# Attention of one group placed between the distance sets of the next, with PSUM in halves and three D slots

## The chip, the cores and the metric

One core of one Trainium2 chip. The metric is device microseconds of one launch. The kernel before took 714.55 us (median of three runs, 711.11 to 714.73).

## The reference

The input is 16 sequences of 256 frames by 64 channels. Three parts follow one another: a depthwise convolution with stride 2 (128 tokens remain), a norm over a whole sequence and a PReLU; an attention whose logits are L1 distances; and a mixture of six experts, of which each token uses two.

```python
h = tok(x)                               # [16, 128, 64]
h = h + attn(layernorm(h))
h = h + ffn(layernorm(h))

def attn(x):                             # 8 heads, width 64
    q, vf, vb = split(x @ wqv_w.T + wqv_b)
    k = x[:, :, None, :] * wk
    a[b,s,t,h] = -sum_w |q[b,s,h,w] - k[b,t,h,w]| / 8
    a = softmax over s, with one more logit of 0
    o = (einsum(a, vf) + einsum(a transposed, vb)).sum(heads)
    y = (o * sigmoid(1.702 * o)) @ fanin_w.T + fanin_b
    return x + y
```

The cost is in the distances: 16 x 8 x 128 x 128 sums over 64 differences. A distance is written as a sum of relu(q - k), taken by VectorE and ScalarE, a sum over the width that TensorE makes with a vector of |wk| as weights, and a linear part.

## The kernel before, in words

The sequences are worked on in eight groups of two (`NG`, `BG`). For one group the distances are made in 16 sets. For a set, eight pieces of 128 x 1024 are written into one half of the tile `D` (`relu_piece`, L386 on VectorE for five of them, L385 on ScalarE for three), each with one column of `neg_x` as its shift, and TensorE adds them into the four banks 0 to 3 of PSUM with 32 small products of 32 output rows each (`distances`, L1013; a float32 product shows as two instructions, so a set is x64). Their weights are a `window` of 32 columns that GpSimd copies out of `hot` for each set (L305). `half_free`, `dve_half` and `act_half` hand the two halves of `D` back and forth. For groups 1 to 6 the sets stand in register loops (`Fori`), two sets to a turn; groups 0 and 7 are written out, because the preparation of groups 1 to 7 and the second norm and the router of groups 0 to 6 are placed between their sets.

When a group's sets are done, `attention(G)` follows as a stage of its own on each engine:

- TensorE projects the next group's queries (`project_q`, L989), the row sums for the linear part (`sum_opening`, L996), and this group's V (a product of 64 rows by 512 columns at L1036, with the bias as a bf16 product at L1033 ahead of each). It transposes A (L1048), mixes (L1063: 32 products of A and of its transpose with V), and opens the next group's sums with eight bf16 products (`start_distances`, L1003).
- ScalarE takes 16 exponentials out of PSUM with their sums (L463), copies half of V (L469) and the transposed A (L474).
- VectorE scales the next queries into the only tile `qn` (L686), normalises A (L715, L717, L721), copies the other half of V (L726), splits the opening into bf16 parts (L704), writes the first two sets' pieces of the next group, and copies the output (L734).
- GpSimd copies the group's x out of `XT` (L337, L339) and finishes the split (L298).

The PSUM banks set this order: 0 to 3 hold the distances and are free only when the exponentials have read them, 4 to 7 hold queries and V in turn.

```python
LOADS = ((0, 1), (1, 2), (2, 4), (4, NG))
EARLY = (slice(0, BG), slice(BG, NB))
LATE = (slice(0, NB - BG), slice(NB - BG, NB))
```

`EARLY` are the parts in which the convolution and the first norm are made (group 0, then the other seven, 896 elements a partition), `LATE` the parts of the second norm and the router (groups 0 to 6, then 7). At the end the experts run in 12 units (two halves of the groups by six experts, 512 columns each): `first_layer` L1120, `first_relu` L539, the routing weights spread over partitions L1129, `second_layer` L1132, `second_relu` L546, `weigh` L809, `third_layer` L1143, and `finish` L815.

Of the kernel before, what the change touches and what calls it, by code (L numbers as in the profile page):

```python
# [20 lines left out]
NJ = 32 // 2  # L21
HEADS_PER_BANK = 512 // GC
# [5 lines left out]
GH = NG // 2  # L28

EARLY = (slice(0, BG), slice(BG, NB))
LATE = (slice(0, NB - BG), slice(NB - BG, NB))
PARTS = 3
PART_ROWS = (0, 64, 96)
CK = PARTS * BG * NE

# [17 lines left out]
for _name, _n in [("conv_b", NB // 2 * C), ("gamma", C), ("beta", C), ("alpha", C), ("fan_b", C),  # L55
                  ("rb2", NE), ("lower", NE * NE), ("bv", 2 * NH * C)]:
    ROWS[_name] = (_at, _at + _n)
    _at += _n
NROWS = _at


def build(nc, x_t, cols, cols2, rows, out):
    with ExitStack() as ctx:
        def sb(name, shape):
            return ctx.enter_context(nc.sbuf_tensor(name, shape, F32))
# [3 lines left out]


        const = [sb("const", [P, NCOLS]), sb("const2", [P, NCOLS2])]
        row = sb("row", [P, NROWS])
        xc = sb("xc", [P, NG, X_ROWS])
        conv = sb("conv", [P, TAPS, P])
        pick_b = ctx.enter_context(nc.sbuf_tensor("pick_b", [P, NE * P], BF16))
        part_b = ctx.enter_context(nc.sbuf_tensor("part_b", [P, NB * NE], BF16))
        cwT_b = ctx.enter_context(nc.sbuf_tensor("cwT_b", [P, NG, T], BF16))
        h = sb("h", [P, NB, C])
        base = sb("base", [P, NB, C])
        xn2x = sb("xn2x", [P, NB, 2, C])  # L80
        tmp = sb("tmp", [P, NB, C])
# [4 lines left out]
        ones = sb("ones", [P, P])  # L86
        XT = sb("XT", [P, NB, T])
        x_now = sb("x_now", [P, BG, T])
        x_next = sb("x_next", [P, BG, T])
        neg_x = sb("neg_x", [P, NB, NJ, TQ])  # L90
# [5 lines left out]


        sum_wq = sb("sum_wq", [P, P])
        sum_bq = sb("sum_bq", [P, P])
        sum_b = sb("sum_b", [P, 1])  # L100
        sum_q = sb("sum_q", [P, 4])
        half_sgn = sb("half_sgn", [P, 4, C])
        rest = sb("rest", [P, GC])
        bv_parts = ctx.enter_context(nc.sbuf_tensor("bv_parts", [P, 2 * NH * C], BF16))
        bv_rest = sb("bv_rest", [P, 2 * NH * C])
        opening = ctx.enter_context(nc.sbuf_tensor("opening", [P, GC], BF16))
        head_row = ctx.enter_context(nc.sbuf_tensor("head_row", [P, NH, P], BF16))
        hot = sb("hot", [P, NH, 62])
        window = sb("window", [P, 2, NH, 32])
        qn = sb("qn", [P, NH, BG, T])  # L110
        D = sb("D", [P, 2, TQ, NH * GC])
# [6 lines left out]
        OT = sb("OT", [P, NG, T])  # L118
        ps = ctx.enter_context(nc.psum_tensor("ps", [P, 8, 512], F32))
        R = ps[:, 0:4, :].rearrange("p k (h n) -> p (k h) n", n=GC)  # L120
# [5 lines left out]
        QV_AT = COLS["wq"][1]  # L126
        BV_AT = ROWS["bv"][0]
        AT_BANK = 2
        XT_BANK, XT_BANKS = (6, 4), 4

        FAN_BANK, X2T_BANK, RH_BANK, CWT_BANK = (4, 7), (6, 7), (4, 7), (2, 7)

        def conv_psum(n):

            return ps[:, 4, 0:BG * C] if n == 0 else ps[:, 0:2, :].rearrange("p k n -> p (k n)")[:, 0:(NB - BG) * C]

        def late_psum(n, banks):
            k = banks[n]
            return ps[:, k, 0:BG * C] if n else ps[:, k:k + 2, :].rearrange("p k n -> p (k n)")[:, 0:(NB - BG) * C]

# [4 lines left out]
        def size(b):  # L145
            return b.stop - b.start

        def groups(b):

            return range(b.start // BG, b.stop // BG)  # L150

        def gsl(b):

            return slice(b.start // BG, b.stop // BG)

        def unit(n):

            return slice(n * GH, (n + 1) * GH)

        def halves(b):  # L160

# [105 lines left out]
        def _(pool):  # L267
# [74 lines left out]
            for k in range(2, NHALF):  # L342
                windows(0, k // 2, (k % 2,))
                if k == 9:
                    root(1, 2)
# [949 lines left out]
```

## Time and profile before

| what | value |
|---|---|
| median of three runs | 714.55 us (711.11 to 714.73) |
| profiled execution, first to last instruction | 713.4 us |
| its mean granted TensorE clock | 0.981 of full speed |
| busy: TensorE, VectorE, ScalarE, GpSimd | 655.8, 585.6, 520.0, 106.0 us |
| instructions | 23098 |
| moved by DMA | 5.45 MB |

The profile is of one execution. Its span leaves out what lies ahead of the first instruction and behind the last; no other time of that execution is given, so the span is set beside the median of the runs. Busy times of TensorE are modelled at their ends: two rows may overlap by some 0.2 us, so a spacing of starts tells more than a length. The trace shows six groups that repeat (1 to 6), a first group with preparation in it, a last one with the second norm in it, and the experts.

### The profile page before, as it was taken

To read this page: it belongs to the slowest core of one execution; us is meant where nothing else is said; L and a number is where in the kernel's file an instruction comes from. 1 tells how busy PE (TensorE), PEld (TensorE's weight loads), DVE (VectorE), ACT (ScalarE), POOL (GpSimd) and SP (SyncE) were. 2 spreads that over 40 slices of the span, in tenths; PEclk is the share of its full clock that TensorE was granted. 3 is DMA by queue.
4 is the path that set the end of the run, shared out by engine and by line. 5 is a ranking of instruction groups with operands and counts; after the bars stand their busy time and mean duration, and the time that the engine had idled before them with its cause. 6 is when DMAs were issued, how large, how long until landed. Compare 5 with 4: busy or idle time off the path is not lost.

```text
span 713.4 us, 23098 instructions
## 1 busy us (share of the span) xinstructions
PE 655.8 (92%) x9502; PEld 425.1 (60%) x9502; DVE 585.6 (82%) x931; ACT 520.0 (73%) x746; POOL 106.0 (15%) x172
## 2 busy tenths in 40 slices
PE   5698889999999999999999999999999999899997
PEld 5455555666566665666566656665666656554654
DVE  5899985899689979899699969996999699996342
ACT  4277753888678868888688858886788678876542
POOL 3322530111021101110101011100201021210000
PEclk9689998999999999999999999999999999999999
DMA  6000000000000000000000000000000000000001
GB/s 252 1 2 2 2 1 1 2 0 0 0 1 0 0 0 0 0 0 0 0 0 0 0 0 0 0 0 0 0 0 0 0 1 2 2 2 2 1 0 31
DMA packets 3407, 5.45 MB, mean 8 GB/s; under 512 B 2224, under 2 KB 2608, under 8 KB 3248
## 3 DMA queue, kind: packets, MB, share of 16 engines
q1 hardware_dynamic: 2944, 3.42, 1.4%
q10 hardware_dynamic: 432, 1.59, 0.6%
q8 instruction: 23, 0.38, 0.2%
q14 instruction: 8, 0.07, 0.0%
HBM read 4.49 MB, written 0.52 MB: 7 GB/s over the span
## 4 chain that ended last, share of the span: by engine, by line
PE 49%; DVE 32%; ACT 8%; issue 7%; DVEq 2%; DMA 1%; POOL 1%; ACTq 0%; SPq 0%; POOLq 0%
PE ps L1013 34%; DVE D L386 25%; ACT A L463 5%; PE ps L1063 3%; DVE A L721 2%; DVEq L386 2%; PE ps L1132 2%; ACT D L385 2%; PE ps L1143 1%; PE ps L1120 1%; DVE V L726 1%; DMA xc<-x_t 1%; PE ps L955 1%; PE ps L1003 1%; PE ps L989 1%
## 5 line engine op out<-in xcount | busy, mean ns | idle before, releaser
L1013 PE MATMUL ps<-D,window 128*32 128x256 f32 x8192 | 461.2, 382 | 35.4 <-DVE D L386 23.3
L386 DVE TENSOR_SCALAR D<-qn,neg_x 128x1024 f32<-128x1024 f32 x640 | 453.1, 779 | 32.3 <-PE ps L1013 31.9
L385 ACT ACTIVATE D<-qn,neg_x 128x1024 f32<-128x1024 f32 x384 | 412.6, 1145 | 69.6 <-PE ps L1013 60.7
L1013 PEld LDWEIGHTS ps<-D,window 128*32 128x32 f32 x8192 | 300.2, 110 | 193.2 <-issue 74.8
L305 POOL COPY window<-hot 128x256 f32 (+1 forms) x114 | 56.1, 492 | 396.5 <-PE ps L1013 396.4
L463 ACT ACTIVATE A<-ps,neg_xw 128x128 f32<-128x128 f32 x128 | 44.9, 402 | 31.2 <-PE ps L1013 31.2
L686 DVE TENSOR_SCALAR qn<-ps,const,inv_wk 128x256 f32<-128x256 f32 x64 | 29.8, 538 | 31.5 <-PE ps L989 31.5
L1036 PE MATMUL ps<-const,x_now 64*128 64x512 f32 x64 | 36.0, 642 | 0.0
L463 ACT ACTIVATION_READ_ACCUMULATOR A<-ps,neg_xw 128x1 f32 x128 | 31.0, 242 | 0.0
L469 ACT ACTIVATE V<-ps 128x1024 f32<-128x1024 f32 x8 | 8.3, 1038 | 25.7 <-PE ps L1036 25.7
L809 DVE TENSOR_TENSOR D<-D,ps 128x512 f32<-128x512 f32 x12 | 8.2, 687 | 21.8 <-ACT D L546 21.8
L1063 PE MATMUL ps<-AT,V 128*64 128x128 f32 x256 | 25.5, 276 | 0.2 <-ACT AT L474 0.2
L1063 PE MATMUL ps<-A,V 128*64 128x128 f32 x256 | 25.1, 273 | 0.0
L337 POOL COPY x_now<-XT 128x256 f32 (+1 forms) x8 | 6.1, 756 | 115.5 <-PE ps L1036 114.8
L721 DVE TENSOR_TENSOR A<-A,rden 128x512 f32<-128x512 f32 x32 | 21.8, 723 | 0.3
L1048 PEld LDWEIGHTS ps<-const,A 128*128 128x128 f32 x128 | 13.7, 141 | 9.9 <-DVE A L721 5.0
L1048 PE MATMUL ps<-const,A 128*128 128x128 f32 x128 | 17.5, 280 | 1.9 <-DVE A L721 1.1
L474 ACT ACTIVATE AT<-ps 128x512 f32<-128x512 f32 x32 | 16.7, 613 | 2.3 <-PE ps L1048 2.3
L280 POOL TENSOR_TENSOR small<-small,minus_half 128x2 f32<-128x2 f32 (+1 forms) x6 | 11.9, 1984 | 40.9 <-DVE small L655 33.1
L1033 PEld LDWEIGHTS ps<-bv_parts,head_row 128*128 128x128 bf16 x32 | 3.1, 97 | 24.2 <-issue 18.6
L1063 PEld LDWEIGHTS ps<-AT,V 128*64 128x64 f32 x256 | 15.9, 137 | 1.7 <-issue 1.7
L1063 PEld LDWEIGHTS ps<-A,V 128*64 128x64 f32 x256 | 16.4, 137 | 0.0
(150 smaller groups left out, 359.8 us busy)
## 6 DMA issues: line engine op xcount, KB each, us to landing
const<-cols SPq DMA_DIRECT2D x1, 1708.5 KB, 12.2
const<-cols ACTq DMA_DIRECT2D x1, 640.0 KB, 7.1
xc<-x_t SPq DMA_DIRECT2D x1, 520.0 KB, 8.9
row<-rows ACTq DMA_DIRECT2D x1, 512.0 KB, 8.3
out<-D SPq DMA_DIRECT2D x2, 256.0 KB, 2.6
row<-rows ACTq DMA_DIRECT2D x1, 405.0 KB, 4.8
xc<-x_t SPq DMA_DIRECT2D x2, 130.0 KB, 7.3
xc<-x_t SPq DMA_DIRECT2D x1, 260.0 KB, 8.4
```

Of the source, the lines that this page charges most:

```text
L305: nc.gpsimd.tensor_copy(window[:, half, :, :], hot[:, :, bass.ds(J * -4 + (30 - 2 * half), 32)]).then_inc(win_ready, 1)
L385: return nc.scalar.activation(dst, qn[:, :, b, :], ACT.Relu, bias=minus_x)
L386: return nc.vector.tensor_scalar(dst, qn[:, :, b, :], minus_x, 0.0, ALU.add, ALU.max)
L463: e = nc.scalar.activation(A[:, hd, b, :], R[:, hd, b * T:(b + 1) * T], ACT.Exp, scale=-0.25, bias=flat(neg_xw[:])[:, bass.ds(G * (BG * NH ...
L474: nc.scalar.activation(AT[:, 2 * k:2 * k + 2, :, :], ps[:, AT_BANK + k, :].rearrange("p (h b t) -> p h b t", h=2, b=BG), ACT.Copy).then_in ...
L686: ins = nc.vector.tensor_scalar(qn[:, hd, :, :], ps[:, 4 + 2 * turn + bank, k * GC:(k + 1) * GC].rearrange("p (b t) -> p b t", b=BG), cst( ...
L721: nc.vector.tensor_tensor(A[:, hs, :, :], A[:, hs, :, :], rden[:, hs, :].unsqueeze(3).to_broadcast([P, HEADS_PER_BANK, BG, T]), ALU.mult). ...
L1013: ins = nc.tensor.matmul(R[32 * g:32 * g + 32, hd, :], window[:, half, hd, :], D[:, half, g, hd * GC:(hd + 1) * GC], start=False, stop=Fal ...
L1036: ins = nc.tensor.matmul(ps[:, 4 + 2 * b + half, :], x_now[rows, b, :], wv[rows, :], start=False, stop=True, skip_group_check=True)
L1048: ins = nc.tensor.transpose(ps[:, AT_BANK + k, n * T:(n + 1) * T], A[:, 2 * k + n // 2, n % 2, :], ident)
L1063: ins = nc.tensor.matmul(ps[C * b:C * b + C, 6, 0:T], V[:, b, d, hd * C:(hd + 1) * C], (AT, A)[d][:, hd, b, :], start=(hd == 0 and d == 0) ...
L1132: nc.tensor.matmul(ps[:, 2 + u % 2, :], cst("w2")[:, e * P:(e + 1) * P], H1[:, u % 2, :], start=True, stop=True).then_inc(h2_psum, 1)
```

## The change

Every engine's list of instructions is written out in full, one loop in Python over groups `S` and sets `k`, without register loops. Between the sets of group S stand the exponentials, the normalisation, the transposes and the mixing of group S - 1, the projection of the queries of group S + 1 and of V for group S. It has these parts:

- PSUM is used in halves: banks 0 to 3 hold the distances of even groups and 4 to 7 those of odd ones (`acc`), and the other half serves as work space (`side`).
- `D` has three slots instead of two halves, counted over all 128 sets; `qn` is double (the second lies in the convolution's input tile `xc`).
- The weights of the distance products are read from `hot` directly, without windows. `XT` is read directly too, without `x_now` and `x_next`.
- The linear part is eight float32 products a group with `lin_w` (`linear_part`) instead of the sum in bf16 parts; its constant goes into `weigh_x`. The bias of V is added by VectorE while it reads V out of PSUM (`save_v`), no longer by a product, and ScalarE copies no part of V.
- `EARLY` has four parts and `LATE` two (groups 0 to 5, then 6 and 7). Group 1 is prepared before the first set. The residual is made by VectorE instead of GpSimd.
- The experts run in three chunks (groups 0 to 3, 4 and 5, 6 and 7) and so in 18 units, six of 512 columns and twelve of 256; the spread weights have one bank, not two.

```diff
-NJ = 32 // 2
+SETS = 16
+SLOTS = 3
-EARLY = (slice(0, BG), slice(BG, NB))
-LATE = (slice(0, NB - BG), slice(NB - BG, NB))
+EARLY = (slice(0, 2), slice(2, 4), slice(4, 10), slice(10, 16))
+LATE = (slice(0, 12), slice(12, 16))
+CHUNKS = ((0, 4), (4, 6), (6, 8))
...
-        D = sb("D", [P, 2, TQ, NH * GC])
+        D = sb("D", [P, SLOTS, TQ, NH * GC])
...
+        qn = (qn0[:], xc_flat[:, 0:NH * GC].rearrange("p (h b t) -> p h b t", h=NH, b=BG))
+        def acc(G):
+            return 4 * (G % 2)
+        def side(S, j=0):
+            return acc(S + 1) + j
+        def R(G):
+            return ps[:, acc(G):acc(G) + 4, :].rearrange("p k (h n) -> p (k h) n", n=GC)
...
 # ScalarE
+            def pieces(S, k):
+                n = S * SETS + k
+                if k == 0:
+                    act.wait_ge(q_ready, 2 * S + 2)
+                    act.wait_ge(neg_x_ready[n_of(S)], 2)
+                if n >= SLOTS:
+                    act.wait_ge(set_free, n - SLOTS + 1)
+                for g, b in ACT_PIECES:
+                    piece = relu_piece(nc.scalar, S, k, g, b)
+                piece.then_inc(act_set, 1)
...
+            for S in range(NG):
+                for k in range(SETS):
+                    pieces(S, k)
...
+                        if k in (1, 3, 5, 7):
+                            exps(S - 1, k // 2)
+                        if k in (6, 8, 10, 12):
+                            save_at(S - 1, k // 2 - 3)
...
 # VectorE
+            def save_v(G, b, bank, order):
+                if G:
+                    dve.wait_ge(o_done, G)
+                dve.wait_ge(bv_loaded, 16)
+                dve.wait_ge(vp_ready, 2 * G + order + 1)
+                for half in range(2):
+                    ins = nc.vector.tensor_tensor(V[:, b, half, :], ps[:, bank[half], :],
+                                                  rw("bv")[:, 512 * half:512 * half + 512], ALU.add)
+                ins.then_inc(v_ready, 1)
...
+                    if S == 0:
+                        if k == 0:
+                            conv_sum(2)
+                            negate_x(1)
+                        if k == 1:
+                            conv_centre(2)
+                            save_xw(1)
...
+                    else:
+                        if k in (2, 4, 6, 8):
+                            normalise(S - 1, k // 2 - 1)
+                        if k == 10 and S + 1 < NG:
+                            save_q(S + 1, 0, side(S, 1))
+                        if k == 12 and S + 1 < NG:
+                            save_q(S + 1, 1, side(S, 1))
+                        if k == 13:
+                            save_o(S - 1)
+                        if k == (14, 12)[S + 1 == NG]:
+                            save_v(S, 1, (side(S, 1), side(S, 2)), 0)
+                        if k == 15:
+                            save_v(S, 0, (side(S, 0), side(S, 3)), 1)
...
+            second_scale(0)
+            for j in range(2):
+                normalise(NG - 1, j)
             router_in(0)
+            for j in range(2, 4):
+                normalise(NG - 1, j)
             router_out(0)
...
 # TensorE
+            def project_v(G, b, bank):
+                for half in range(2):
+                    rows = slice(C * half, C * half + C)
+                    ins = nc.tensor.matmul(ps[:, bank[half], :], XT[rows, BG * G + b, :], wv[rows, :],
+                                           start=True, stop=True, skip_group_check=True)
+                ins.then_inc(vp_ready, 1)
+            def linear_part(G):
+                for m in range(4):
+                    for i in range(2):
+                        rows = slice(C * i, C * i + C)
+                        ins = nc.tensor.matmul(R(G)[:, 4 * i + m, :], lin_w[rows, m, :], XT[rows, BG * G:BG * G + BG, :],
+                                               start=(m % 2 == 0), stop=False, skip_group_check=True)
+            def distances(S, k):
+                n = S * SETS + k
+                pe.wait_ge(dve_set, n + 1)
+                pe.wait_ge(act_set, n + 1)
+                at = 2 * (SETS - 1 - k)
+                for hd in range(NH):
+                    for g in range(TQ):
+                        ins = nc.tensor.matmul(R(S)[32 * g:32 * g + 32, hd, :], hot[:, hd, at:at + 32],
+                                               D[:, n % SLOTS, g, hd * GC:(hd + 1) * GC], start=False,
+                                               stop=(k == SETS - 1), skip_group_check=True, tile_position=(0, 32 * g))
+                ins.then_inc(set_free, 1)
...
+            for S in range(NG):
+                for k in range(SETS):
+                    distances(S, k)
+                    if S == 0:
+                        if k == 0:
+                            pe.wait_ge(q_ready, 2)
+                            transpose_x(1)
+                            sum_tokens(2, 0)
+                        if k == 1:
+                            weigh_x(1)
...
+                        if k in (2, 4, 6, 8):
+                            transpose_a(S - 1, k // 2 - 1)
+                        if k in (5, 7, 9, 11):
+                            mix(S - 1, (k - 5) // 2)
+                        if S + 1 < NG:
+                            if k == 8:
+                                pe.wait_ge(at_ready, 4 * (S - 1) + 3)
+                                project_q(S + 1, 0, side(S, 1))
+                            if k == 10:
+                                pe.wait_ge(q_ready, 2 * (S + 1) + 1)
+                                project_q(S + 1, 1, side(S, 1))
+                            if k == 12:
+                                pe.wait_ge(q_ready, 2 * (S + 1) + 2)
+                                project_v(S, 1, (side(S, 1), side(S, 2)))
+                        if k == 13:
+                            pe.wait_ge(o_saved, S)
+                            pe.wait_ge(at_ready, 4 * S)
+                            project_v(S, 0, (side(S, 0), side(S, 3)))
...
+                if S == 1:
+                    pe.wait_ge(v_ready, 4)
+                    weigh_x(3)
+                    pe.wait_ge(xw_ready[3], 1)
+                if S + 1 < NG:
+                    pe.wait_ge(v_ready, 2 * S + 2)
+                    linear_part(S + 1)
...
+            def spread_weights(u):
+                if u >= 1:
+                    pe.wait_ge(h2c_ready, u)
...
+            for u in range(1, len(UNITS) + 1):
+                if u < len(UNITS):
+                    second_layer(u)
+                    spread_weights(u)
+                if u + 1 < len(UNITS):
+                    first_layer(u + 1)
+                third_layer(u - 1)
```

After group 7's last set TensorE transposes the second norm of groups 0 to 5 (`transpose_x2(0)`), makes their router and the attention of group 7, and goes on to the units. In group 7 itself VectorE has `gated(0)` after set 1, `add_residual(0)` after set 10 and the norm after sets 11 and 14; TensorE has `project_y(0)` after set 8.

## Rows read from the trace of the kernel before

**Rows 1.** The page, parts 1 and 2: busy time by engine, and the granted clock.

```profile
PE 655.8 (92%) x9502; PEld 425.1 (60%) x9502; DVE 585.6 (82%) x931; ACT 520.0 (73%) x746; POOL 106.0 (15%) x172
...
PEclk9689998999999999999999999999999999999999
```

**Rows 2.** Timeline of the loop of distances in group 2: start, length, instruction, count, idle before.

```profile
218.12 6.59 ACT L385 ACTIVATE D<-qn,neg_x 128x1024 f32<-128x1024 f32 x6 [0.98 <-PE ps L1013]
...
218.14 6.98 DVE L386 TENSOR_SCALAR D<-qn,neg_x 128x1024 f32<-128x1024 f32 x10 [0.58 <-PE ps L1013]
...
221.77 7.11 PE L1013 MATMUL ps<-D,window 128*32 128x256 f32 x128 [0.45 <-DVE D L386]
```

**Rows 3.** Timeline of TensorE between the distances of groups 2 and 3.

```profile
266.62 2.00 PE L989 MATMUL ps<-x_next,const 64*128 64x256 f32 x16
...
268.55 0.70 PE L996 MATMUL ps<-x_next,sum_wq 128*128 128x256 f32 x2
...
270.07 1.12 PE L1036 MATMUL ps<-const,x_now 64*128 64x512 f32 x2
...
275.25 2.35 PE L1048 MATMUL ps<-const,A 128*128 128x128 f32 x16
...
277.54 0.44 PE L1063 MATMUL ps<-AT,V 128*64 128x128 f32 x4
...
281.19 1.05 PE L1003 MATMUL ps<-opening,head_row 128*128 128x256 bf16 x8
...
282.16 2.58 PE L1013 MATMUL ps<-D,window 128*32 128x256 f32 x44
```

**Rows 4.** Timeline of the last group, whose code has no loop.

```profile
592.22 3.66 PE L1013 MATMUL ps<-D,window 128*32 128x256 f32 x64 [0.67 <-ACT D L385]
...
595.81 1.83 PE L1077 MATMUL ps<-const,tmp 128*128 128x128 f32 x14
...
597.57 7.11 PE L1013 MATMUL ps<-D,window 128*32 128x256 f32 x128
...
610.64 6.84 DVE L386 TENSOR_SCALAR D<-qn,neg_x 128x1024 f32<-128x1024 f32 x10
```

**Rows 5.** Groups of instructions by form on VectorE: count, busy us, mean ns, idle before.

```profile
L686 DVE TENSOR_SCALAR qn<-ps,const,inv_wk 128x256 f32<-128x256 f32 x64 | 29.8, 538 | 31.5 <-PE ps L989 31.5
...
L721 DVE TENSOR_TENSOR A<-A,rden 128x512 f32<-128x512 f32 x32 | 21.8, 723 | 0.3
...
L809 DVE TENSOR_TENSOR D<-D,ps 128x512 f32<-128x512 f32 x12 | 8.2, 687 | 21.8 <-ACT D L546 21.8
...
L589 DVE TENSOR_REDUCE small<-h 128x14 f32<-128x896 f32 x3 | 3.2, 1077 | 0.0
```

**Rows 6.** Windows: us, busy and instructions by engine, granted clock, DMA.

```profile
91.00:97.00 6.00, 6.00 (x72) 3.99 (x69) 3.81 (x6) 0.11 (x1) 0.69 (x2) 0.72 0.00 0
...
226.00:309.00 83.00, 78.76 (x1277) 51.36 (x1272) 72.05 (x109) 66.87 (x93) 9.86 (x22) 1.00 0.00 0
```

**Rows 7.** Timeline of group 0: VectorE's first distance pieces, and an idle of TensorE.

```profile
32.56 3.41 DVE L386 TENSOR_SCALAR D<-qn,neg_x 128x1024 f32<-128x1024 f32 x5
...
90.88 5.35 PE L1013 MATMUL ps<-D,window 128*32 128x256 f32 x64 [3.06 <-issue]
```

**Rows 8.** Timeline from the last set of distances to the last VectorE instruction.

```profile
649.20 3.66 PE L1013 MATMUL ps<-D,window 128*32 128x256 f32 x64
...
671.16 0.68 DVE L809 TENSOR_TENSOR D<-D,ps 128x512 f32<-128x512 f32 x1
...
702.35 1.02 PE L1120 MATMUL ps<-xc,const 128*128 128x512 f32 x2
...
703.30 0.39 PE L1129 MATMUL ps<-cwT_b,pick_b 36*128 36x512 bf16 x1
...
703.41 0.69 ACT L539 ACTIVATE D<-ps,const 128x512 f32<-128x512 f32 x1 [1.06 <-PE ps L1120]
...
709.71 0.69 DVE L815 TENSOR_TENSOR D<-h,ps 128x512 f32<-128x512 f32 x1 [1.25 <-PE ps L1143]
```

More of the change, by code:

```diff
@@ L143, in rw @@
             return row[:, a:b]
[L145 to L160, printed above, removed]
-            m = b.start + (size(b) + 1) // 2
-            return slice(b.start, m), slice(m, b.stop)
-        def flat(ap):
-            return ap.rearrange("p a b -> p (a b)")
+        QV_AT = COLS["wq"][1]
+        BV_AT = ROWS["bv"][0]
         ident = cst("ident")
@@ L246, in build, with n_of @@
-        UNITS = [(n, e) for n in range(2) for e in range(NE)]
+        UNITS = [(c, e) for c in range(len(CHUNKS)) for e in range(NE)]
+        CHUNK_PART, Y_BANK = (0, 0, 1), (6, 7, 4)
+        def n_of(G):
+            return next(n for n, b in enumerate(EARLY) if b.start <= BG * G < b.stop)
         block = ctx.enter_context(nc.Block())
@@ L552, in _ @@
+            exps(NG - 1, 0)
+            save_x2t(0)
+            exps(NG - 1, 1)
+            router_hidden(0)
+            exps(NG - 1, 2)
+            exps(NG - 1, 3)
+            router_exp(0, 1)
+            first_relu(0)
+            router_exp(0, 2)
+            for j in range(4):
+                save_at(NG - 1, j)
+            first_relu(1)
+            second_relu(0)
+            save_cwt(0)
+            for u in range(1, len(UNITS)):
                 if u + 1 < len(UNITS):
@@ L1019, in attention @@
[L1019 to L1030 removed]
+                pe.wait_ge(xt_ready[n], 1)
@@ L1067, in attention @@
-                ins.then_inc(o_done, 1)
-                if not last:
-                    pe.wait_ge(e_ready, G * BANKS + BANKS)
-                    start_distances(G + 1)
+                        ins = nc.tensor.matmul(ps[:, bank + half, k * GC:(k + 1) * GC], wq[rows, 2 * turn + k, :],
+                                               XT[rows, BG * G:BG * G + BG, :], start=(k == 0), stop=True,
+                                               skip_group_check=True)
+                ins.then_inc(qp_ready, 1)
@@ new lines, in _ @@
+            pe.wait_ge(v_ready, 2 * NG)
+            transpose_x2(0)
+            router_first(0)
+            for j in range(4):
+                transpose_a(NG - 1, j)
+                if j == 1:
+                    router_second(0)
+                if j == 2:
+                    first_layer(0)
+            for j in range(4):
+                mix(NG - 1, j)
+            pe.wait_ge(rh_ready[0], 1)
+            first_layer(1)
+            second_layer(0)
+            pe.wait_ge(at_ready, 4 * NG)
```

1181 lines of the change are left out of this document (543 added, 638 removed).

## The prediction, made before any run of the changed kernel

> **What bounds the kernel now.** I read the page first. TensorE (PE) is busy 92% of the span at full clock almost throughout, VectorE (DVE) 82%, ScalarE (ACT) 73% [rows 1]. That reads like a PE bound, but one busy share covers two kinds of stretch, so next came the timeline of a steady group. Inside the loop of distances a pair of sets lasts 7.56 us on every engine, the spacing of its rows: DVE works 6.98 and waits 0.58 for PE, PE works 7.11 and waits 0.45 for DVE, ACT works 6.59 and waits 0.97 [rows 2]. With two halves of D, each engine stops once a pair for the other. Eight pairs make some 60 us. Then, from 266.62 to 282.16, 15.5 us pass in which PE does no distances: query projection, V, transposes, the mixing products, the opening [rows 3]. A group is 60.0 + 15.5 = 75.5 us. In those 15.5 us DVE and ACT make only one set pair ahead, so the work of three engines there lies end to end. That is where a reordering can gain; the loop's own 0.45 a pair is the smaller part.
>
> **The change in a steady group.** Each engine now has one list per group: 16 sets with everything else between them. I sum each engine's list, since with three slots an engine may be two sets ahead of another.
>
> PE. One set lasts 3.66 us and two 7.11 [rows 2, 4], so a further set adds 3.45: 16 x 3.45 = 55.2. Query projection: 266.62 to 268.5, 1.9. The same row prices linear_part, also eight products of 64 rows by 256 columns: 1.9 (the sum_opening product, the eight bf16 openings and their split are gone). V: one product of 512 columns lasts 1.12, so one of 256 would take over 0.5, yet eight of those take 1.9, 0.24 each: two row halves run side by side. Without the bias product between them the V halves can too, so two pairs at 1.05: 2.1 (serial: 4.2). Transposes 275.25 to 277.54: 2.3. Mixing 277.54 to 281.19: 3.65 [rows 3]. Sum 67.05.
> Interleaving adds changes of shape. In the last group a set followed by another product holds PE 3.59 instead of 3.45 (592.22 to 595.81), and after the product two sets again take 7.11 [rows 4]: 0.14 per insertion. There are 12 insertion points in a group (after sets 2, 4 to 13 and 15): 1.7. PE's group: **68.7**. The Trainium skill, TensorEngine Tiling, Key Properties, says that switching the tiling mode drains the engine, which speaks against this interleaving; the trace agrees that there is a cost and puts it at 0.14, and a larger drain is rival 3.
> Bounds: nothing for the switch and 1.9 for V gives 66.9; twice the switch and serial V gives 72.5.
>
> DVE. Ten pieces in straight code take 6.84 [rows 4], against 6.98 in the register loop: 16 x 3.42 = 54.7. Queries 29.8 us for 64, so 3.7 a group; four products with the reciprocal at 0.68, 2.7, with eight tiny operations that follow one another at 0.22, 1.8; V now four additions out of PSUM at 0.68, 2.7; output copy 0.3 [rows 5]. Sum **65.9**.
> ACT. Busy 66.87 in 83 us of the steady stretch [rows 6], so 60.9 in 75.5; it loses its V copy and the opening's: under 60. POOL's windows, x copies and splits vanish.
>
> So PE binds, with DVE 2.8 us under it. I walked one group by these numbers for each wait: the exponentials wait for the last set, 1.4 us of them before each ACT set; the first mixing product after set 5 wants an AT copy that is 2 us old; the query projection after set 8 wants the third AT copy, done about 0.2 us before; linear_part wants V read out, which DVE has done by the last set when it is a set ahead. None ends last. Gain 6.8 us a group for groups 3 to 6.
>
> **Groups 0 to 2.** DVE starts pieces at 32.6 [rows 7]. Four 896-element operations (1.08 each) leave the stretch ahead of it, about fourteen of 128 and two of 384 enter; from the rows of 512 and 896 elements (0.687, 1.077) [rows 5] an operation costs 0.17 us plus 1.02 ns an element, so that is a wash, and the opening's subtractions go: start 31.5. DVE's list in group 0: 54.7 for sets plus 19.0 of normalisation, residual, projections and V for groups 0 and 1. But two waits enter: negate_x(1) stands behind set 0's pieces and needs a transpose that PE has behind distances(0, 0); save_xw(1) stands behind pieces 1 and needs weigh_x(1) behind distances(0, 1). Set 0 ends near 39.8, negation done 41.6, pieces 1 at 45.0, PE idle over 4 us. After an idle of 3.06 us the next set took 5.35 instead of 3.66 at a mean granted clock of 0.72 [rows 6, 7], so set 1 ends at 50.3 and DVE goes on at about 51.5, 11.3 us later than its own work asks. The Trainium skill, TensorE: Matmul & The Clock Gate, the table Why this matters, asks for no such gaps; the row agrees. DVE then enters group 1 at 31.5 + 54.7 + 19.0 + 11.3 = 116.5, PE finishes group 0 at 118.7.
> Group 1 on PE: 68.7 plus six input transposes 1.5, weigh_x(2) 1.8, losses 1.3: ends 192. DVE's 70.9 is hidden. Group 2 opens with weigh_x(3) and with PE waiting for save_xw(3), two sets and a negation down DVE's list: 4.2 us together; it ends at 192 + 68.7 + 4.2 = 265.
>
> **Groups 3 to 7.** 4 x 68.7 = 274.8. Group 7 has no next queries, but project_y(0) 1.5 and linear_part before it: 68.1. Last set ends at 265 + 274.8 + 68.1 = 607.9 (before: 652.9 [rows 8]).
>
> **After the last set.** Before, weigh(0) ends 19.0 after the last set (671.84 against 652.86), and the rest takes 41.6 [rows 8]: 60.5. After: the second norm's transposes, router and top-2 of groups 0 to 5 now lie here, behind exponentials: x2 copied at +2.4, router hidden +4.9, logits +7.1, router_out +10.1 to +16.8, copies +19.3, weigh(0) ends +20.5. Then 18 units, not 12. With one bank for the spread weights, spread(u) waits for weigh(u-1), and first_layer, first_relu(u+1), second_relu(u) and weigh(u) follow one another. For 512 columns: spread 0.32, first 1.02, two relus 0.63 + 0.69, weigh 0.69, waits 0.12: 3.47 [rows 8], where PE's own list is 0.95 + 0.32 + 0.96 + 0.9 = 3.13. For 256 columns, by the 0.17 + 1.02n form and half the products: 2.04. Four units of 3.47, one of 2.7, twelve of 2.04: 41.1. Exposed besides: router_out(1) 3.0, the router after unit 5 1.0, the rest 0.6. Then last product 0.6, finish 0.4, store as before 3.0 (709.71 + 0.69 to 713.4). Sum 20.5 + 41.1 + 4.6 + 4.0 = 70.2: **9.7 us slower** than before.
>
> **Sum.** 607.9 + 70.2 = 678.1 us of span. The profiled span is 713.4 and the median 714.55, 1.15 above it, so 679.
>
> **The rivals.** 1. The hand-offs survive: three lists of 69, 66 and 60 us keep catching each other and a set loses the 0.22 us it loses now. For six groups 16 x 0.22 x 6 = 21: 700. For it: query projection has 0.2 us of margin. Against: one more slot.
> 2. Cheap end: switches hidden, V side by side, PE 66.9, group 0 stalls half: 679 - 11 - 6 = 662. For it: LDWEIGHTS waits of "issue" kind cost nothing in the loop.
> 3. Slower: shape switches. 12 a group, some 96 in all; they decide once each costs 0.37 + 0.14 = 0.51 us. At 0.75 us the time is 679 + 96 x 0.61 = 738. Against: the switch rows show 0.14 going out and nothing coming back.
> 4. No change: DVE less than a set ahead at the group's end, so that linear_part waits for V and the next group starts as late as now. It would take 36 / 8 = 4.5 us a group: 715. Against: DVE's 2.8 us of slack.
>
> **How the numbers follow.** Forecast 0.55 (its own range 667 to 692), rival 1 0.18, rival 2 0.15, rival 3 0.08, rival 4 0.04. The first three are faster, 0.88; about 0.5%, 3.6 us, is what a measurement of this kernel tells from no change. Rival 4 splits 0.03 same and 0.01 slower, with rival 3 0.09 slower. Range 655 to 702: PE's group from 66.9 to 72.5 and the cheap and hand-off cases.
>
> **What would show it.** Steady groups 68 to 69 us apart; PE idle there under 1 us a group; DVE's ten pieces 6.8; sets 0 and 1 separated by about 5 us with a low clock after them; V pairs about 1.05; last set near 608; 512-column units 3.5 us apart and 256-column ones 2.0. Wrong if PE waits for DVE in the middle of steady groups, or if a set after an insertion takes well over 3.6.

## The result and the profile after

The changed kernel took 702.5 us (median of four runs, 701.48 to 704.44), beside 714.14 us for the kernel before (711.11 to 714.73). The ratio is 0.985, with a 95% interval of 0.982 to 0.988: faster beyond the noise, but by less than 2%, and by 11.6 us where 35 were forecast. The time lies 0.5 us above the range.

The profiled execution took 703.12 us, and its span is 701.3. The page, busy time and the slices:

```profile
span 701.3 us, 21265 instructions
PE 656.2 (94%) x9564; PEld 392.2 (56%) x9564; DVE 573.1 (82%) x1031; ACT 500.9 (71%) x742; POOL 15.7 (2%) x20
PE   5668879999999999999999999999999999979887
PEclk9878999999999999999999999999999999976989
```

Set beside [rows 1], the middle is fuller and the ends are thinner: TensorE (PE) is at 9 from the seventh slice to the 35th, and its granted clock falls in the first slices and in the last five. GpSimd's 106 us fell to 15.7; little could come of that, as GpSimd made up 1% of the chain that ended last in the kernel before.

**The steady groups** did what was forecast. The windows of groups 3 and 4 (us, busy and instructions by engine, clock, DMA) answer to [rows 6]:

```profile
268.50:338.00 69.50, 69.50 (x1148) 40.55 (x1146) 63.71 (x107) 58.49 (x85) 0.00 (x0) 1.00 0.01 2
338.00:407.50 69.50, 69.50 (x1148) 40.56 (x1146) 63.71 (x107) 58.49 (x85) 0.00 (x0) 1.00 0.01 2
```

TensorE has no idle at all, VectorE (DVE) 5.8 us, ScalarE (ACT) 11.0. A group repeats every 69.5 us, against 75.5 before. The timeline of TensorE inside a group, which takes the place of the separate stage in [rows 3]:

```profile
288.08 3.66 PE L988 MATMUL ps<-D,hot 128*32 128x256 f32 x64
291.67 0.44 PE L1008 MATMUL ps<-AT,V 128*64 128x128 f32 x4
...
292.69 3.66 PE L988 MATMUL ps<-D,hot 128*32 128x256 f32 x64
296.29 0.66 PE L996 MATMUL ps<-const,A 128*128 128x128 f32 x4
296.87 3.66 PE L988 MATMUL ps<-D,hot 128*32 128x256 f32 x64
```

From the start of one set to the start of the next it takes 4.61 us over a quarter of the mixing (288.08 to 292.69), 4.18 over a quarter of the transposes (292.69 to 296.87), and 3.45 over nothing.

**Group 0** has the two forecast stalls, here in TensorE's timeline:

```profile
35.30 4.07 PE L988 MATMUL ps<-D,hot 128*32 128x256 f32 x64
39.30 0.44 PE L943 MATMUL ps<-const,xn2x 128*128 128x128 f32 x2
39.57 0.28 PE L936 MATMUL ps<-small,ones 128*128 128x6 f32 x2
44.25 6.39 PE L988 MATMUL ps<-D,hot 128*32 128x256 f32 x64 [4.40 <-DVE D L295]
...
54.99 5.28 PE L988 MATMUL ps<-D,hot 128*32 128x256 f32 x48 [3.58 <-DVE D L295]
```

The first three sets start 8.95 and 10.74 us apart, and after each idle stretch a set takes over 6 us in place of 3.66: 6.39, and 6.14 for the third, of which this view, ending at 60, holds only 48 of 64 instructions. Group 0 ends at 121.7.

**After the last set** (it ends at 615.5; before 652.9, [rows 8]) the span runs on for 85.8 us, where the kernel before needed 60.5 and the forecast said 70.2. The two windows up to and behind the first `weigh`:

```profile
615.50:640.20 24.70, 18.53 (x119) 12.93 (x117) 11.42 (x36) 13.16 (x45) 0.00 (x0) 0.79 0.00 1
640.20:701.30 61.10, 51.57 (x208) 31.93 (x207) 16.83 (x51) 18.38 (x41) 1.01 (x1) 0.86 0.04 9
```

The same two stretches of the kernel before:

```profile
652.86:672.00 19.14, 17.95 (x114) 9.37 (x113) 10.90 (x29) 13.43 (x45) 0.00 (x0) 1.00 0.01 2
672.00:713.00 41.00, 36.61 (x167) 20.88 (x166) 13.15 (x38) 15.19 (x27) 0.70 (x1) 1.00 0.06 14
```

The column before the last two is the granted clock. Before, TensorE was busy for 94% of the first window and kept its full clock; the V products and the first expert layer filled the time in which the exponentials ran. After, V is done earlier, the second norm's transposes and the router of groups 0 to 5 stand here instead, TensorE is busy for 75%, with three waits of 1.5 to 1.9 us, and it is granted 0.79. No run moved V back, so which of the two made the waits is not shown. Its timeline:

```profile
617.84 1.50 PE L1036 MATMUL ps<-XT,const 128*64 128x512 f32 x4 [1.52 <-ACT XT L363]
...
624.34 1.11 PE L996 MATMUL ps<-const,A 128*128 128x128 f32 x4 [1.87 <-DVE A L623]
...
628.67 0.69 PE L1008 MATMUL ps<-AT,V 128*64 128x128 f32 x4 [0.66 <-ACT AT L346]
629.12 0.67 PE L1008 MATMUL ps<-A,V 128*64 128x128 f32 x4
...
638.97 0.37 PE L1080 MATMUL ps<-cwT_b,pick_b 36*128 36x512 bf16 x1 [1.68 <-ACT xn2x L382]
...
640.87 2.07 PE L1061 MATMUL ps<-XT,const 128*128 128x512 f32 x2
...
651.22 1.05 PE L1093 MATMUL ps<-const,D 128*128 128x128 f32 x8
```

Rows of four mixing instructions (two float32 products) start 0.43 us apart where they started 0.22 apart in the loop, and a first layer lasts 2.07 where 1.13 is its time at full clock. The mixing took 6.0 us (628.67 to 634.65) against the 3.65 of [rows 3]. The granted clock stood at half from 623.3 to 633.5, from 640.3 to 650.5, and once more for 6.8 us from 677.9.

### The profile page after: what moved, and what is told of

The parts are those of the page before. It is cut to its first block and busy times, and to the rows that moved or that the text cites. A ratio compares the mean times of both kernels' runs of the same rounds, so it can differ in the third digit from the quotient of the medians.

```text
span 701.3 us, 21265 instructions
## 1 busy us (share of the span) xinstructions
PE 656.2 (94%) x9564; PEld 392.2 (56%) x9564; DVE 573.1 (82%) x1031; ACT 500.9 (71%) x742; POOL 15.7 (2%) x20
## 5 line engine op out<-in xcount | busy, mean ns | idle before, releaser
L988 PE MATMUL ps<-D,hot 128*32 128x256 f32 x8192 | 470.4, 385 | 15.5 <-DVE D L295 10.1
L988 PEld LDWEIGHTS ps<-D,hot 128*32 128x32 f32 x8192 | 258.6, 111 | 210.8 <-issue 30.8
L294 ACT ACTIVATE D<-xc,neg_x 128x1024 f32<-128x1024 f32 x192 | 206.7, 1151 | 43.5 <-PE ps L988 43.5
L294 ACT ACTIVATE D<-qn,neg_x 128x1024 f32<-128x1024 f32 x192 | 205.6, 1149 | 36.4 <-PE ps L988 29.2
L295 DVE TENSOR_SCALAR D<-qn,neg_x 128x1024 f32<-128x1024 f32 x320 | 216.5, 746 | 4.2 <-PE ps L988 3.7
L295 DVE TENSOR_SCALAR D<-xc,neg_x 128x1024 f32<-128x1024 f32 x320 | 216.2, 746 | 3.2 <-PE ps L988 3.0
L638 DVE TENSOR_TENSOR V<-ps,row 128x512 f32<-128x512 f32 x32 | 20.6, 685 | 7.9 <-PE ps L1008 4.1
L977 PE MATMUL ps<-XT,lin_w 64*128 64x256 f32 x128 | 18.4, 434 | 6.2 <-DVE neg_xw L588 6.2
L996 PEld LDWEIGHTS ps<-const,A 128*128 128x128 f32 x128 | 14.2, 146 | 15.7 <-issue 11.4
L597 DVE TENSOR_SCALAR xc<-ps,const,inv_wk 128x256 f32<-128x256 f32 x32 | 15.2, 536 | 9.3 <-PE ps L961 9.2
L597 DVE TENSOR_SCALAR qn<-ps,const,inv_wk 128x256 f32<-128x256 f32 x32 | 15.1, 535 | 7.5 <-PE ps L961 7.5
```

Of the source, the lines that this page charges most:

```text
L294: return nc.scalar.activation(dst, qn[S % 2][:, :, b, :], ACT.Relu, bias=minus_x)
L295: return nc.vector.tensor_scalar(dst, qn[S % 2][:, :, b, :], minus_x, 0.0, ALU.add, ALU.max)
L597: ins = nc.vector.tensor_scalar(qn[G % 2][:, hd, :, :], ps[:, bank + half, k * GC:(k + 1) * GC].rearrange("p (b t) -> p b t", b=BG), cst(" ...
L638: ins = nc.vector.tensor_tensor(V[:, b, half, :], ps[:, bank[half], :], rw("bv")[:, 512 * half:512 * half + 512], ALU.add)
L977: ins = nc.tensor.matmul(R(G)[:, 4 * i + m, :], lin_w[rows, m, :], XT[rows, BG * G:BG * G + BG, :], start=(m % 2 == 0), stop=False, skip_g ...
L988: ins = nc.tensor.matmul(R(S)[32 * g:32 * g + 32, hd, :], hot[:, hd, at:at + 32], D[:, n % SLOTS, g, hd * GC:(hd + 1) * GC], start=False, ...
```

## The experiments

There were twelve kernels. Each stands with the kernel before on the same chip. "The tail" is always the span from the end of the last set's row to the last instruction, in the profiled run, and "half clock up to the second unit" is the time that the granted clock stood at half between the last set and the third `weigh` (20.5 us in the changed kernel). A ratio stands with its 95% interval, a time alone or with the range of its runs.

**1. Two banks for the spread weights.** A part of the change undone, in the tail alone.

```diff
+        def p_bank(u):
+            return 5 if u % 2 == 0 or u == 7 else 7 if u < 6 else 6
...
-                if u >= 1:
-                    pe.wait_ge(h2c_ready, u)
+                if u >= 2:
+                    pe.wait_ge(h2c_ready, u if u in (7, 8) else u - 1)
```

> Undoes one part of the change, in the tail alone: the expert weights of odd units are spread into a second PSUM bank (7, then 6), so that TensorE no longer waits after each unit for VectorE's product before it may spread the next one's. Theory A (the single bank chains spread, product, third layer in series and costs TensorE's overlap): a 512-column unit comes down from 3.5 to 3.8 us to about 3.1 to 3.2, a 256-column unit from 2.3 to about 1.9, TensorE is idle less and its clock falls less; the end comes 6 to 10 us earlier, 693 to 697 us against 702.5. Theory B (the units are as long as TensorE's own work at the granted clock and the clock falls for reasons ahead of the units): the steps stay within 0.2 us of what they are, and the time within 2 us of 702.5.

Measured: 697.6 us, ratio 0.979 (0.975 to 0.983), so 4.9 us less than the change; whether it is 2% below the kernel before stays open. But this median lies between two groups of three runs: 693.8 to 694.7 us at a mean granted clock of 0.975, and 700.5 to 700.6 at 0.960. The changed kernel ran at 0.961 to 0.966, so at a like clock the bank is worth some 1.9 us. The trace, of a run of the first group, says the same: a 256-column unit came from 2.30 to 2.11 us, and from the first `weigh` to the last it took 49.5 us, against 51.5 with one bank in run 11, both at a granted clock of 1.00. The tail was 76.1 us, and the rest of its gain is the clock's, at half for 6.8 us up to the second unit. So theory A was too large in its steps; B, a time within 2 us of the change, holds at a like clock and not by the median. Run 10 measures the bank once more.

**2. Twelve units in place of eighteen.**

```diff
-CHUNKS = ((0, 4), (4, 6), (6, 8))
+CHUNKS = ((0, 4), (4, 8))
...
-                nc.vector.tensor_tensor(H2c[:, u % 2, 0:n], H2[:, u % 2, 0:n], ps[:, 5, 0:n],
+                nc.vector.tensor_tensor(H2c[:, u % 2, 0:n], H2[:, u % 2, 0:n], ps[:, 4 + u % 2, 0:n],
```

Two banks come with it, and the last norm and router are placed at units 1 to 5.

> The tail's experts in two chunks of four groups, so 12 units of 512 columns in place of 6 of 512 and 12 of 256, with two PSUM banks for the spread weights, and the second norm and router of the last two groups laid between units 1 and 5. Theory A (the extra 6 units and their single bank are what the tail lost, beside the clock): from the last distance set's end to the span's end the tail takes 68 to 74 us instead of 85.8, and the whole comes to 688 to 693 us. Theory B (the tail is long because the clock falls after the last set and the router of the last groups stands in the open): the tail stays at 82 us or more, since fewer but longer units save as much as the router of the last groups, now nearer to the units that need it, puts back; the whole at 699 to 706 us.

Measured: 694.4 us, ratio 0.971 (0.966 to 0.976). The tail was 77.6 us, between the two theories, with the clock at half for 20.5 us up to the second unit, as in the changed kernel. So the edit takes some 8 us with that stretch left as it was. By runs 1 and 10 the banks are 1 to 2 us of them; fewer units and the moved router, which no run separates, are the rest.

**3. Group 1's x transposed before the first set.**

```diff
+            pe.wait_ge(q_ready, 2)
+            transpose_x(1)
             linear_part(0)
...
-                            pe.wait_ge(q_ready, 2)
-                            transpose_x(1)
-                            sum_tokens(2, 0)
-                        if k == 1:
                             weigh_x(1)
+                            sum_tokens(2, 0)
```

> Group 1's transposes of x stand ahead of group 0's first linear part, and its product with the distance weights right after the first set instead of the second, so that nothing of group 1's inputs stands between the first sets. Theory A (TensorE's in-order queue behind these pieces makes the stalls of the first sets, steps of 8.95 and 10.73 us where 3.5 is the rule, and they put the clock at half): the first three steps come to under 16 us from 26.1, and the whole to 692 to 696 us. Theory B (the first sets wait for VectorE's and ScalarE's own start-up, whatever stands between them): the stall moves to another step, and group 0 ends within 1.5 us of 121.7; the whole at 701 to 704 us.

Measured: 688.9 us, ratio 0.967 (0.964 to 0.969), so 13.6 us less from two pieces moved. TensorE's timeline of the same sets:

```profile
35.65 3.66 PE L988 MATMUL ps<-D,hot 128*32 128x256 f32 x64
...
40.32 3.66 PE L988 MATMUL ps<-D,hot 128*32 128x256 f32 x64
44.64 3.66 PE L988 MATMUL ps<-D,hot 128*32 128x256 f32 x64 [0.66 <-DVE D L295]
```

Three steps of 8.95, 10.74 and 6.39 became 4.67, 4.32 and 3.91: 13.2 us. Group 0 ended at 109.3 instead of 121.7 and the last set at 601.5 instead of 615.5. Theory A, and more than it asked. The tail stayed at 85.5.

**4. Filling products in the tail.** Products whose result nobody reads are added; the output is the same.

```diff
+            def keep(*columns):
+                for n in columns:
+                    nc.tensor.matmul(ps[:, 0, 0:n], ident, cst("w1")[:, 0:n], start=True, stop=True)
...
             transpose_x2(0)
+            keep(512, 256)
             router_first(0)
             for j in range(4):
+                if j == 2:
+                    keep(512, 384)
                 transpose_a(NG - 1, j)
...
+            keep(512, 256)
             spread_weights(0)
```

> Adds to TensorE's work of the tail products whose result nobody reads: 768 columns ahead of the router's first layer of the first six groups, 896 in the middle of the last group's transposes of the attention, 768 ahead of the first spread of weights; nothing else is changed and the result is the same. Theory A (the idle stretches of 1.5 to 1.9 us after the last set put the clock at half, and that is what lengthened the last mixing from 3.65 to 6.0 us and the first units to 4.8 and 8.4): the granted clock stays at full from 615 to about 650 us, the mixing takes 3.7 to 4.2 us, and the end comes 3 to 8 us earlier. Theory B (the tail's chain runs over VectorE and ScalarE, the clock is a by-product): the time is within 1 us of 702.5, or up to 2 us above it by the added products.

Measured: 696.0 us, ratio 0.977 (0.974 to 0.979): 6.5 us less, with more work. The window up to the first `weigh`, and the start of the mixing:

```profile
615.30:640.00 24.70, 22.66 (x141) 13.77 (x139) 11.58 (x36) 14.04 (x47) 0.00 (x0) 0.93 0.00 1
```

```profile
621.96 2.54 PE L1100 MATMUL ps<-const 128*128 128x512 f32 x4
...
628.21 0.44 PE L1008 MATMUL ps<-AT,V 128*64 128x128 f32 x4 [1.07 <-ACT AT L346]
628.45 0.42 PE L1008 MATMUL ps<-A,V 128*64 128x128 f32 x4
```

The mixing took 3.65 us again, the tail 79.2, with 3.4 us of half clock up to the second unit in place of 20.5. Theory A. Only TensorE's idle time was filled, nothing was shortened, so the half clock was a cause and no by-product.

**5. Two D slots.** A part of the change undone: one number.

```diff
-SLOTS = 3
+SLOTS = 2
```

> Undoes one part of the change alone: two D slots in place of three; the attention stays between the distance sets. Theory A (the third slot is what lets VectorE and ScalarE run on while TensorE does the attention, so that TensorE never waits for a piece): with two slots a set's pieces can start only when the set two before it is done, TensorE waits after the steps that hold attention, and a steady group grows from 69.5 us to 71 to 74; the whole comes to 712 to 730 us, at or above the 714 of before. Theory B (the order of the work is what removed the waits, the slot is spare): a steady group stays within 0.3 us of 69.5 and the whole within 3 us of 702.5.

Measured: 751.4 us, ratio 1.052 (1.050 to 1.054), 48.9 us more than the change and slower than before. Windows of groups 3 and 4, and TensorE's timeline where group 3 waits longest:

```profile
285.20:360.80 75.60, 71.50 (x1151) 41.35 (x1145) 63.94 (x106) 58.89 (x85) 0.00 (x0) 0.98 0.01 2
360.80:437.80 77.00, 72.88 (x1148) 41.88 (x1144) 63.86 (x106) 58.83 (x85) 0.00 (x0) 0.96 0.01 2
```

```profile
321.80 0.66 PE L996 MATMUL ps<-const,A 128*128 128x128 f32 x4
325.70 2.08 PE L961 MATMUL ps<-XT,const 64*128 64x256 f32 x8 [3.24 <-ACT AT L346]
```

and ScalarE's at the same place:

```profile
321.93 3.23 ACT L294 ACTIVATE D<-xc,neg_x 128x1024 f32<-128x1024 f32 x3 [1.38 <-PE ps L988]
325.07 0.57 ACT L346 ACTIVATE AT<-ps 128x512 f32<-128x512 f32 x1
```

The query projection after set 8 needs the third copy of the transposed A. ScalarE has that copy behind its pieces of set 10, and with two slots these must wait for set 8 to end: a round through both queues in which TensorE waits 3.24 us, every group, with half clock behind it (the projection lasts 2.08 in place of 1.14). A steady group is back at 75.6 to 77 us; before it was 75.5. In this order of the work, placing the attention between the sets without the third slot would have gained nothing in the loop. That is theory A, beyond the sizes that it gave; another place for the copy was not tried.

**6. The mixings in one block.**

```diff
-                        if k in (5, 7, 9, 11):
-                            mix(S - 1, (k - 5) // 2)
+                        if k == 11:
+                            for j in range(4):
+                                mix(S - 1, j)
```

> Undoes another part: the four mixings of a group, which stand one each after the sets 5, 7, 9 and 11, all stand after set 11; the transposes, projections and three slots stay. Theory A (TensorE sets the pace of a steady group by the sum of its own work, so where that work stands matters only by what it takes to break off and take up the sets again, some 0.1 to 0.2 us each): three insertions fewer make a steady group 0.2 to 0.6 us shorter, unless the 5 us block of mixing and second query projection is longer than the lead that three slots give, where it is 0 to 1 us longer; the whole at 699 to 706 us. Theory B (the placing between the sets is what keeps VectorE and ScalarE fed and with that TensorE): the block makes them stop, a set later waits for them, and a steady group comes to 71 us or more; the whole at 712 or more.

Measured: 696.7 us, ratio 0.975 (0.973 to 0.977). A steady group took 69.2 us:

```profile
268.90:338.10 69.20, 68.79 (x1149) 40.92 (x1144) 63.64 (x106) 58.23 (x85) 0.00 (x0) 1.00 0.01 2
```

```profile
303.18 1.14 PE L961 MATMUL ps<-XT,const 64*128 64x256 f32 x8 [0.41 <-ACT AT L346]
```

The step over the whole block is 7.24 us, 3.79 above a bare set, where four single steps of 4.62 had 4.68 above it: 0.30 us for each insertion saved. Half of that goes to a new wait of 0.41 us ahead of the query projection. By the last set 2.4 us were won (613.1). Theory A in the loop; the whole came out below its 699 to 706. The rest came in the tail, 81.1 us with the same instructions, 4.7 less: there the half clock lasted 10.2 us up to the second unit instead of 20.5.

**7 and 8. Together.** Edits 1, 3 and 4; then edits 2, 3 and 4.

> Three of the edits together: group 1's x transposed before the first set, the expert weights spread through two banks, and the filling products in the tail. Each alone took 13.6, 4.9 and 6.5 us from the 702.5. Theory A (they act in different places and add up): 676 to 680 us, the tail after the last set at 70 to 73 us from 85.8. Theory B (two banks and filling both gain by the same thing, a clock that does not fall in the tail, so only the larger of the two counts): 681 to 684 us, the tail at 76 to 79.

> The same with the 12 units of 512 columns in place of 18 units, so: group 1's x early, two chunks and two banks, filling products. Each alone took 13.6, 8.1 and 6.5 us. Theory A (they add up): 673 to 677 us, the tail after the last set at 68 to 72 us. Theory B (twelve units and filling overlap in what they gain): 679 to 683 us.

Measured: 680.5 us, ratio 0.951 (0.949 to 0.953), tail 75.1; and 676.0 us, ratio 0.946 (0.944 to 0.947), tail 69.3. The first lies 3.0 us above the sum of its three edits, with a tail nearer to its theory B: two banks and filling had gained partly by the same clock. With the bank at the 1.9 us of a like clock the sum is 680.5. The second lies within 2 us of the sum.

**9. One square moved behind set 9**, on top of edit 3.

```diff
-                        if k == 8:
+                        if k == 9:
                             square(2, 2)
```

> Group 1's x early (688.9 us), and one square of the first norm on ScalarE stands behind the pieces of set 9 of group 0 instead of set 8: there ScalarE waited 5.8 us for VectorE's centring, which stands behind VectorE's pieces of set 9, and so its own pieces 9 came late and TensorE was idle 4.2 us. Theory A (that order alone makes the step of 8.9 us): the step comes to 4.6 to 5.5 us, the half clock after it goes, and the whole comes to 684 to 686 us. Theory B (VectorE's list in group 0, 54.7 us of sets and 19 of other work, sets its end): the wait moves on and the whole stays within 1 us of 688.9.

Measured: 686.7 us (681.5 to 687.5), ratio 0.961 (0.957 to 0.964), not clearly apart from the 0.967 of run 3. The step of 8.93 us became 4.70, but later steps grew to 5.32, 7.18 and 5.96 (4.65, 4.40 and 4.65 in run 3), so that group 0 ended 73.4 us after its first set began, and not 73.6: theory B for the loop. The profile names VectorE as what TensorE waits for in the first two of these steps (0.60 and 2.40 us); the third holds a set at half clock. What the profiled run gained on run 3 lies in the tail, 82.6 us against 85.5, with the same instructions.

**10. One bank with twelve units**, all else as in run 8; the wait ahead of the spread is again for the unit just before.

```diff
-                nc.tensor.matmul(ps[:, 4 + u % 2, 0:(end - first) * T], ...
+                nc.tensor.matmul(ps[:, 5, 0:(end - first) * T], ...
```

> As the kernel with group 1's x early, twelve units and the filling products (676.0 us), but the spread weights of all units go through one PSUM bank again. Theory A (the one bank makes first relu, second relu, product and spread a chain of 3.5 to 3.8 us a unit where TensorE's own list is 3.3): eleven units of 512 columns grow by 0.2 to 0.5 us each and the whole comes to 679 to 682 us. Theory B (the bank does not matter, twelve units gained by their number alone): a unit stays at 3.3 us and the whole within 1 us of 676.0.

Measured: 677.3 us, ratio 0.950 (0.947 to 0.952), against 0.946 (0.944 to 0.947). VectorE's `weigh`, one bank and then (in the kernel of run 12) two:

```profile
663.97 0.69 DVE L715 TENSOR_TENSOR D<-D,ps 128x512 f32<-128x512 f32 x1 [2.84 <-ACT D L399]
667.49 0.69 DVE L715 TENSOR_TENSOR D<-D,ps 128x512 f32<-128x512 f32 x1 [2.84 <-ACT D L399]
```

```profile
657.10 0.69 DVE L715 TENSOR_TENSOR D<-D,ps 128x512 f32<-128x512 f32 x1 [2.59 <-ACT D L399]
660.38 0.69 DVE L715 TENSOR_TENSOR D<-D,ps 128x512 f32<-128x512 f32 x1 [2.59 <-ACT D L399]
```

A unit takes 3.52 us with one bank and 3.28 with two. Theory A in the step, at its lower end, and only in four of the eleven steps; on the whole the bank costs 1.2 us by the medians, less than theory A said. In the profiled runs it is 0.96 us from the first `weigh` to the last (44.41 against 43.45, both at a granted clock of 0.96). The tails differ by 2.2 (71.6 against 69.3 in run 8), but 1.3 of that lies ahead of the first `weigh`, where the granted clock was 0.92 with one bank and 1.00 with two.

**11. Filling and block together.**

> The filling products of the tail (696.0 us) and the four mixings as one block (696.7 us) together. Theory A (the block's own worth is what it takes from the loop, 2.3 us by the last set's end; the other 3.5 us that it took from 702.5 are the tail's granted clock, which stood at half for 10.2 us there instead of 20.4 up to the second unit, and filling takes the same): 693 to 695 us. Theory B (the block itself takes 5.8 us): 689 to 691 us.

Measured: 693.1 us, ratio 0.972 (0.970 to 0.974), which is 2.9 below filling alone: theory A. It also gives the tail of the change (18 units, one bank) at full clock up to its last 1.5 us:

```profile
613.60:640.00 26.40, 23.85 (x158) 14.77 (x154) 12.60 (x38) 14.73 (x48) 0.00 (x0) 1.00 0.00 1
640.00:689.70 49.70, 39.77 (x183) 24.39 (x182) 15.68 (x48) 16.69 (x38) 1.01 (x1) 0.99 0.05 11
```

Its tail is 76.0 us: the first `weigh` ended 20.9 us after the last set, the last one 51.5 later, 3.6 to the end.

**12. All that helped**: edits 2, 3, 4, 6 and 9, and 1024 more filling columns ahead of `transpose_cw(1)`.

> All edits that helped: group 1's x early, the square behind set 9, mixings in a block, twelve units with two banks, filling products in the tail, and 1024 more columns of them ahead of the last transposes of the weights. Theory A (sums: 676.0 less 3 to 4 for the square, 2.3 for the block, 1 to 1.5 for the clock after the last router): 668 to 671 us. Theory B (what one saves the next wait takes): 672 to 676 us.

Measured: 669.3 us (669.1 to 669.6), ratio 0.938 (0.937 to 0.940): 6.2% faster than before and 4.7% faster than the change. Its tail is 67.8 us; the window over it, from 0.2 us before, has a granted clock of 1.00:

```profile
599.30:667.30 68.00, 60.73 (x318) 34.77 (x310) 27.63 (x79) 29.03 (x74) 1.01 (x1) 1.00 0.04 8
```

## Why the prediction was right in the loop and wrong behind it

The forecast of the span was 678.1 us; it was 701.3. Of the 23.2 us, 7.6 arose up to the last set and 15.6 after it.

- **A steady group, 68.7 forecast, 69.5 measured.** TensorE binds without idle, VectorE and ScalarE lie under it (63.7 and 58.5 us busy; 65.9 and under 60 forecast), and the gain is 6.0 us a group, 6.8 forecast. The largest miss is the mixing: 4.68 us for its four insertions, 3.65 + 4 x 0.14 = 4.21 forecast. Run 6 put an insertion of the mixing at 0.30, not 0.14. The transposes and query projections add 0.3; V and `linear_part` fit to 0.03. V pairs took 1.13, so they do run side by side (1.05 forecast). The rule in the Trainium skill, TensorEngine Tiling, Key Properties, that a switch of the tiling mode drains the engine, agrees with a cost at each insertion, and the run gives its size. Rival 3 (0.51 a switch) is out, and so is rival 4, as TensorE has no wait ahead of `linear_part` there.
- **Why PE binds.** The prediction took the third slot for granted ("with three slots an engine may be two sets ahead of another"). Run 5 shows that in this order the whole gain of the loop hangs on it. Rival 1 named the weak place, the query projection with 0.2 us of margin; with two slots exactly that is where it stalls, with three it holds.
- **Group 0.** VectorE's first pieces started at 31.36 (31.5 forecast), both stalls came at the places named, and the group ended at 121.7 (118.7). The forecast allowed one idle of 4 us; there were two, of 4.40 and 3.58, with slow sets after both. Run 3 shows that the order of two calls was the cause, as the prediction had it.
- **The last set: 607.9 forecast, 615.5 measured**: 3.0 from group 0, -0.5 from groups 1 and 2 together, 5.1 from groups 3 to 7, of which group 7 has 1.9, with a wait of 1.11 us for VectorE in it.
- **After the last set: 70.2 forecast, 85.8 measured. This is the step that failed**, in two terms. First, all rows of this part were read at full clock. The prediction had charged group 0 for half clock after an idle [rows 6, 7], laid out the waits of the tail, and did not ask the same question there. At full clock the same instructions, with filling between them, take 76.0 us (run 11), so the clock cost 9.8: 3.7 up to the first `weigh` (24.6 against 20.9) and 6.1 in the units (57.6 against 51.5). Filling alone gave 6.5 of it back. Second, the units were sized too small by 5.8 us (51.5 against 45.7). A 256-column unit takes 2.30 us, not 2.04: the first relu starts 0.74 us after the first layer's product does, where half of 1.02 was forecast, and a relu takes 0.47 where the form taken from VectorE's rows gives 0.43. The twelve steps of such units, with what stands exposed among them, took 30.6 us (29.1 forecast). The larger part is in the first five steps, 20.8 us against 16.6: there the extra products of the bias (1.1), `project_y(1)` (0.7) and the wait for the second norm (1.5) stand in the chain. The first `weigh` (20.9 against 20.5) and the store (3.6 against 4.0) were right.

So the gain of 45 us that was forecast in the loop came to 37.4 (last set at 615.5 instead of 652.9), and 25.3 of it were given back in the tail, where 9.7 were forecast. None of the four rivals was this: rival 1 gives nearly this time, 700, by chance, as its mechanism is refuted by the steady windows. The range left out the case because no rival priced the tail.

## What to carry to other kernels

When work is taken out of a stretch to be hidden elsewhere, ask what it had been covering there: V and the first layer had kept TensorE busy while the exponentials ran, and run 4 shows that products in that stretch, even useless ones, keep its clock up. Read the granted clock for each stage, charge idle stretches at the end as well as at the start, and where the chain runs over other engines fill TensorE's waits with products that nobody reads. A reordering over several in-order queues and the depth of the buffer between them are one decision: count, for each wait, how many sets ahead the awaited instruction stands in its own queue.

## What the runs showed of the hardware

- The granted clock fell to half (1.2 of 2.4 GHz) 7.8 us after the last set although no wait of TensorE up to the first `weigh` was longer than 1.87 us; there are five waits in that window, 6.2 us together. The Trainium skill, TensorE: Matmul & The Clock Gate, the table Why this matters, asks for no idle gap between bursts of products above a length that none of these waits reached. Here shorter ones were enough, and the measurement decides. Runs 4, 11 and 12 show that products with no use serve to fill them.
- How long half clock lasts is not a property of the instructions alone: the tail of the changed kernel had 20.5 us of it up to the second unit, and the same instructions 10.2 in another kernel whose last set ended 2.4 us earlier (run 6). A wait of 2.75 us for VectorE late in the units has 6.8 us of half clock at it in the changed kernel and none in run 11. Even one kernel differs from run to run: 693.8 to 694.7 us at a mean clock of 0.975 and 700.5 to 700.6 at 0.960 (run 1), 687.1 at 0.975 and 694.1 to 694.9 at 0.962 (run 2). So differences of up to 7 us between kernels with such tails say little of the edit unless their clocks are alike. With the tail filled and the clock at 1.00 there, the runs of run 12 lie within 0.4 us.
- Two products of 64 rows in different row halves, 512 columns each, took 1.13 us for the pair, as one does alone.
